# Gated delta rule and ternary FFN on 8 cores: stages of four heads over 512 tokens in place of chunks of 16 heads

## The diff under test

A stage is now four heads over the 512 tokens of a tile, so there are 32 stages, each with 16 units of projection and then four chunks of 128 tokens of the same four heads, which follow each other through one state. The units of a stage stay in SBUF (`kqb` in three copies, `vgb` in two); `ch_s` is gone. The decay rows are computed once per stage on 16 rows (chunk, head) instead of once per tile, with small transfers through HBM. The doubling levels of the chunks are laced with an offset of four steps. The mask product moves from GpSimd to VectorE; the subtraction after it stays on GpSimd. `W_o` is cast to bf16 in HBM during stages 20 to 27 and loaded by SyncE. In the second part SyncE issues the load of `x` for block tb + 2 ahead of the wait for block tb's result. At the start the constants are loaded ahead of the first weights.

```diff
-def schedule(NT1, NCH):
+def schedule(NT1):
+    NS = 4 * NT1
...
+    for s in range(NS):
+        ti, g = s // 4, s % 4
+        if g == 0:
+            dense.append((4.3, ("ab", ti, 0)))
+            dense.append((0.0, ("ga", ti, 0)))
+        for u in range(16):
+            i = s * 16 + u
+            if u == 8:
+                caps.append(len(dense))
+            if i + WR - 1 < NS * 16:
                 dense.append((0.0, ("wl", i + WR - 1)))
             dense.append((2.1, ("pj", i, 0)))
...
     def drive(us):
         owed[0] += us
         while pos[0] < len(dense) and owed[0] > 0:
+            if done[0] + 2 < NS and pos[0] >= caps[done[0] + 2]:
+                return
             owed[0] -= piece()
...
+    def levels(s):
+        def chain(c):
+            return [("mask", s, c), ("At", s, c)] + [("lev", s, c, lev) for lev in range(7)]
+
+        return laced(chain(0) + chain(2), [None] * LAG + chain(1) + chain(3))
+
+    def serial(s):
         L = []
...
-        L = [("dec", cc, g) for g in range(4)] if cc else []
-        L += [("R", cc, 0), ("R", cc, 1), ("w", cc, 0), ("R", cc, 2), ("w", cc, 1), ("o", cc, 0), ("S", cc, 0),
-              ("R", cc, 3), ("w", cc, 2), ("o", cc, 1), ("S", cc, 1), ("w", cc, 3), ("ss", cc, 0),
-              ("o", cc, 2), ("S", cc, 2), ("ss", cc, 1), ("o", cc, 3), ("S", cc, 3), ("ss", cc, 2), ("ss", cc, 3)]
-        return L
...
+        for c in range(4):
+            L += [("dec", s, c)] if s >= 4 or c else []
+            L += [("R", s, c), ("w", s, c), ("o", s, c), ("S", s, c)]
+            if c:
+                L.append(("ss", s, c - 1))
+        return L + [("ss", s, 3)]
...
     finish(0)
-    run(front(0) + levels(0), 1.35 * cost[0] / CPT)
...
+    run(front(0) + levels(0), cost)
+    for s in range(NS):
+        sr = serial(s)
+        if s + 1 < NS:
+            finish(s + 1)
+            if s == 0:
+                owed[0] = 6.0
+            f = front(s + 1)
+            lv = levels(s + 1)
+            tot = len(sr) + len(f) + len(lv)
+            run(laced(sr, f), cost * (len(sr) + len(f)) / tot)
+            run(lv, cost * len(lv) / tot)
         else:
-            run(s, us)
+            run(sr, cost)
...
-    ch_s = dram("ch_s", [NCH, 128, NF * 128], BF16, "Internal")
...
+    kqb = sb(ea, "kqb", [128, 3 * 4096], BF16)
+    vgb = sb(ea, "vgb", [128, 2 * 4096], BF16)
...
         x_load(0)
-        for i in range(WR - 1):
-            w_load(i)
         for dst, src in ((ident_b, c_ident), (mask_b, c_mask), (strict_b, c_strict), (oh_b, c_oh)):
             e.dma_start(out=dst[:, :], in_=src[:, :]).then_inc(s_cP, 16)
         e.dma_start(out=rows_b[:, :], in_=c_rows[:, 128:384]).then_inc(s_cP, 16)
+        for i in range(WR - 1):
+            w_load(i)
...
+            elif k == "mask":
+                _, s, c = it
+                G = 4 * s + c
+                w.wait_ge(s_ev["NW"], 2 * G + 2)
+                if G >= 2:
+                    w.wait_ge(s_ev["X"], at["X", G - 2, 6, 0] + 1)
+                e.tensor_tensor(tx_all(c)[:, :, 1, :], hd(araw[:, c * 512:(c + 1) * 512]),
+                                strict_b[:, :].unsqueeze(1).broadcast_to([128, 4, 128]), op.mult).then_inc(s_mask, 1)
...
             elif k == "R":
...
-                w.wait_ge(s_sbf, G - 3)
...
+                w.wait_ge(s_ev["em"], 4 * s + c + 1)
+                w.wait_ge(s_sbf, g_sbf(s, c))
...
+        x_load(1)
         for tb in range(NTB):
-            if tb + 1 < NTB:
-                x_load(tb + 1)
             if tb + 2 < NTB:
                 of_load(tb + 2)
+                x_load(tb + 2)
             w.wait_ge(s_o, tb + 1)
             e.dma_start(out=y_out[tb * 128:(tb + 1) * 128, :], in_=yv(tb)).then_inc(s_out[tb % 3], 16)
```

More of the change, by code:

```diff
@@ L65, in schedule @@
     ends = []
[L66 to L71, removed]
+    caps = []
+    for s in range(NS):
[8 more added lines that the diff above has]
+            if i + WR - 1 < NS * 16:
@@ L92, in schedule @@
[L92 to L100, removed]
+            if u == 1 and g == 0 and ti + 1 < NT1:
+                dense.append((0.0, ("x", ti + 1)))
+            if u == 2:
+                dense.append((0.0, ("gh", s)))
@@ L101, in schedule @@
+            if u == 9:
+                dense.append((0.0, ("pk", s)))
+                dense.append((0.0, ("pm", s)))
+            if u == 12:
+                dense.append((0.0, ("rl", s)))
+            if u == 13:
+                dense.append((0.3, ("ct", s)))
+            if 4 <= s < 12 and u % 2 == 1:
+                dense.append((0.0, ("f1", (s - 4) * 8 + u // 2)))
+            if s == 11 and u == 15:
                 dense.append((0.1, ("fa",)))
-            if ti in (3, 4) and f % 2 == 1:
-                dense.append((0.0, ("f2", (ti - 3) * 32 + f // 2)))
@@ L104, in schedule @@
-        dense.append((0.0, ("st", ti * 32 + 31)))
+            if 12 <= s < 20 and u % 2 == 1:
+                dense.append((0.0, ("f2", (s - 12) * 8 + u // 2)))
+            if 20 <= s < 28 and u % 8 == 4:
+                dense.append((0.0, ("wc", (s - 20) * 2 + u // 8)))
         ends.append(len(dense))
     dense.append((0.0, ("wo",)))
-    cost = [sum(c for c, _ in dense[(ends[t - 1] if t else 0):ends[t]]) for t in range(NT1)]
+    cost = sum(c for c, _ in dense[ends[3]:ends[7]]) / 4
     pos = [0]
@@ L109, in schedule @@
     owed = [0.0]
[L110 to L119, removed]
+    done = [0]
     def piece():
@@ L181, in emit, with laced @@
             x1 = fill("X", (G, lev, 1)) if 1 <= lev <= 4 else None
-            out.append(("lev", cc, g, lev, y, x0, x1))
+            out.append(("lev", s, c, lev, y, x0, x1))
         else:
-            _, cc, g = it
-            out.append((k, cc, g, fill(k, (4 * cc + g,))))
+            _, s, c = it
+            out.append((k, s, c, fill(k, (4 * s + c,))))
         if k == "o" and it[2] == 3:
-            done_o[0] += 1
-            loads()
-        return weight.get(k, 0)
+            done[0] += 1
+        return 1
     def run(steps, us):
-        n = sum(weight.get(s[0], 0) for s in steps)
-        for s in steps:
-            if emit(s):
+        n = sum(x[0] not in ("mask", "dec") for x in steps)
+        for x in steps:
+            if emit(x):
                 drive(us / n)
-    def zipped(a, b):
+    def laced(a, b):
         L = []
@@ L200, in zipped @@
             L += a[i:i + 1] + b[i:i + 1]
-        return L
+        return [x for x in L if x]
     finish(0)
-    run(front(0) + levels(0), 1.35 * cost[0] / CPT)
[L205 to L214, removed]
+    run(front(0) + levels(0), cost)
[10 more added lines that the diff above has]
+            run(lv, cost * len(lv) / tot)
         else:
-            run(s, us)
+            run(sr, cost)
     while pos[0] < len(dense):
@@ L362, in stage_a @@
     s_ev = {k: sem(f"{k}_ev") for k in kinds}
-    order, at = schedule(NT1, NCH)
-    NU = NT1 * NF
-    t0, t1, gc, lnb, lnk, lnq = (st[:, i * T1:(i + 1) * T1] for i in range(6))
-    def ci(i):
[L370 to L376, removed]
+    order, at = schedule(NT1)
@@ new lines, in stage_a, with unit_out @@
+    NS = 4 * NT1
+    NU = NS * 16
+    ga0, ga1, gsl, lsl = (ga[:, i * T1:(i + 1) * T1] for i in range(4))
+    gc, m1, m2, m4, em1 = (mst[:, i * 128:(i + 1) * 128] for i in range(5))
+    ee = mst[:, 640:768]
+    lnkq = mst[:, 768:1024]
+    def ci(i):
+        return (i // 16) * 12 + i % 16
+    def unit_out(i):
+        s, u = i // 16, i % 16
+        if u < 8:
+            b = (s % 3) * 4096 + u * 512
+            return kqb[:, b:b + 512]
+        b = (s % 2) * 4096 + (u - 8) * 512
+        return vgb[:, b:b + 512]
@@ new lines, in kq, with kq_all, kq_rhs, vg @@
+    def kq(s, z, hh, c):
+        b = (s % 3) * 4096 + z * 2048 + hh * 512 + c * 128
+        return kqb[:, b:b + 128]
+    def kq_all(s, c):
+        return kqb[:, (s % 3) * 4096:(s % 3 + 1) * 4096].rearrange(
+            "p (z h c t) -> p z h c t", z=2, h=4, c=4)[:, :, :, c, :]
+    def kq_rhs(s, hh, c):
+        return kq_all(s, c)[:, :, hh, :]
+    def vg(s, z, c):
+        return vgb[:, (s % 2) * 4096:(s % 2 + 1) * 4096].rearrange(
+            "p (z h c t) -> p z h c t", z=2, h=4, c=4)[:, z, :, c, :]
@@ L402, in sync_fn, with state, cslot, n_dec @@
+    def state(t, s):
+        return t[:, (s % 4) * 512:(s % 4 + 1) * 512]
+    def cslot(t, s, c):
+        b = (s % 2) * 2048 + c * 512
+        return t[:, b:b + 512]
+    def n_dec(s, c):
+        return 4 * s + c + 1 - min(s + 1, 4)
+    def g_sbf(s, c):
+        return 4 * s + c if c else 4 * s - 12
     def sync_fn(e):
@@ new lines, in sync_fn @@
+            elif k == "ga":
+                _, ti, z = it
+                w.wait_ge(s_gg, 2 * ti + z + 1)
+                for g in range(4):
+                    e.dma_start(out=gl_s[ti, g, z, :, :, :].rearrange("c h t -> h c t"),
+                                in_=(gsl, lsl)[z][4 * g:4 * g + 4, :].rearrange("h (c t) -> h c t", c=4)).then_inc(s_gls, 16)
+            elif k == "gh":
```

(168 more changed lines are left out.)

608 lines of the change are left out of this document (227 added, 381 removed).

## The program it belongs to

```python
# x: (8, 4096, 2048); 16 heads, key and value size 128
qkv = x @ W_qkv                                   # 2048 -> 6144
ab = x @ W_ab                                     # a (16), b (16), gate (2048)
a, bb, gate = split(ab, [16, 32])
qkv = silu(causal_depthwise_conv(qkv, conv_w))    # 4 taps
q, k, v = split(qkv, 3)
beta = sigmoid(bb) * 2.0
g = -exp(A_log) * softplus(a + dt_bias)
q = l2norm(q) * 128 ** -0.5 ; k = l2norm(k)
def step(S, inp):                                 # per head, along the tokens
    S = S * exp(g)
    delta = (v - k @ S) * beta
    S = S + outer(k, delta)
    return S, q @ S
o = scan(step) * silu(gate)
o = o * rsqrt(mean(o * o) + EPS) * o_norm_w
x = layernorm(x + o @ W_o)
# FFN: activations rounded to 8 bit by row, weights to -1, 0, 1 times alpha
x = layernorm(x + absmax_act(x) @ ternary(weight).T + bias)
```

## The kernel as it stood

| | |
|---|---|
| median of 3 runs | 5239.07 us (5224.05 to 5625.69) |
| the profiled execution | 5224.63 us, span 5223.1 us |
| TensorE matmul, busy | 4394.4 us (84%) |
| VectorE, busy | 2321.2 us (44%) |
| ScalarE, busy | 2468.6 us (47%) |
| GpSimd, busy | 1283.4 us (25%) |
| DMA | 639.45 MB, mean 122 GB/s |
| granted TensorE clock, slowest core | 0.938 |

### Its profile

The page is one execution under the profiler, slowest core; times in us unless marked ns, Lnnn a source line. Parts: engine busy times, 40 slices in busy tenths (PEclk is TensorE's granted clock), DMA queues, the critical chain, the costliest instruction groups (busy, mean ns, idle before and its releaser), DMA issues. The chain is left out here.

```text
span 5223.1 us, 85710 instructions; the slowest of 8 cores (5194.0 to 5223.1 us)
## 1 busy us (share of the span) xinstructions
PE 4394.4 (84%) x27414; PEld 2290.3 (44%) x27906; DVE 2321.2 (44%) x4328; ACT 2468.6 (47%) x4253; POOL 1283.4 (25%) x1369
## 2 busy tenths in 40 slices
PE   6979888878877888778988888988886689989998
PEld 2434444444444444444445444544544334444443
DVE  1204454445444544354445445444557733333333
ACT  2324545544555555555555555455544433333333
POOL 2203222322232223222332332233222211111111
PEclk9989999999998999899999999999997799999999
DMA  9988667656665676667656666656571032222221
GB/s 148 164 164 161 137 136 146 137 131 138 136 134 127 139 150 135 132 132 151 130 123 129 132 127 139 115 128 125 119 133 47 27 144 91 90 81 81 81 81 73
DMA packets 347263, 639.45 MB, mean 122 GB/s; under 512 B 35929, under 2 KB 241424, under 8 KB 333904
## 3 DMA queue, kind: packets, MB, share of 16 engines
q0 software_dynamic: 81744, 294.48, 34.8%
q1 hardware_dynamic: 265088, 339.46, 20.8%
HBM read 794.84 MB, written 133.43 MB: 178 GB/s over the span
## 5 line engine op out<-in xcount | busy, mean ns | idle before, releaser
L597 PE MATMUL pD<-wo_sb 128*128 128x512 bf16 x7872 | 1958.9, 392 | 105.4 <-ACT wo_sb L813 68.2
L597 PEld LDWEIGHTS pD<-wo_sb 128*128 128x128 bf16 x8192 | 775.7, 100 | 974.6 <-issue 258.8
L1041 DVE TENSOR_TENSOR txz<-pA,txz 128x512 bf16<-128x512 f32 x1024 | 640.8, 684 | 279.1 <-PE pA L712 276.9
L785 ACT ACTIVATE xp<-pA 128x512 bf16<-128x512 f32 x896 | 516.9, 596 | 478.6 <-PE pA L704 348.9
L498 POOL DMA_DIRECT2D wo_sb<-w_t x512 | 295.2, 577 | 1237.9 <-PE pD L597 1195.3
L1188 PE MATMUL psB<-tern_sb,qxT 128*128 128x512 bf16 x2005 | 462.0, 389 | 83.9 <-DVE qxT L1282 81.3
L523 POOL TENSOR_TENSOR sqb<-wo_sb 128x512 bf16<-128x512 bf16 x256 | 264.5, 1033 | 934.7 <-ACT wo_sb L813 850.1
L1165 PE MATMUL psA<-wo_sb,ofsb 128*128 128x512 bf16 x2000 | 450.3, 380 | 13.1 <-DMA ofsb<-of_s 10.4
L704 PE MATMUL pA<-xp,txz 128*128 128x128 bf16 x3072 | 314.1, 228 | 130.4 <-ACT xp L785 77.8
L712 PE MATMUL pA<-txz,xp 128*128 128x256 bf16 x2048 | 338.7, 281 | 56.3 <-ACT xp L785 56.1
L813 ACT ACTIVATE wo_sb<-pD 128x512 bf16<-128x512 f32 x384 | 229.2, 597 | 302.3 <-PE pD L612 195.3
(11 more groups left out here) (162 smaller groups left out, 5669.1 us busy)
## 6 DMA issues: line engine op xcount, KB each, us to landing
wo_sb<-w_t POOLq DMA_DIRECT2D x512, 512.0 KB, 6.4
ch_s<-wo_sb SPq DMA_DIRECT2D x256, 256.0 KB, 3.3
qc<-ch_s SPq DMA_DIRECT2D x32, 2048.0 KB, 9.4
wo_sb<-dg_s SPq DMA_DIRECT2D x336, 128.0 KB, 3.5
fw<-ffn_t SPq DMA_DIRECT2D x128, 256.0 KB, 4.3
xin<-x SPq DMA_DIRECT2D x32, 1024.0 KB, 7.0
y<-yb SPq DMA_DIRECT2D x32, 1024.0 KB, 4.9
wo_sb<-xT POOLq DMA_DIRECT2D x32, 512.0 KB, 10.2
```

The lines of the kernel that those rows point to most:

```text
L597: mm = e.matmul(pD[i % 2][:, :], wq[:, wl + kt * 128: wl + (kt + 1) * 128], xf[:, sl + kt * T1: sl + (kt + 1) * T1], start=kt == 0, stop=k ...
L785: return e.activation(dst, src, AF.Copy, bias=0.0, scale=1.0)
L1041: e.tensor_tensor(v[:, 2 * j:2 * j + 2, 0:2, :], pA[u[0]][:, :].rearrange("p (h z t) -> p h z t", h=2, z=2), v[:, 2 * j:2 * j + 2, 0:3:2, ...
```

## Measured

Slower: a run takes 3.8% more time than it did.

The changed kernel takes 5430.6 us (5427.4 to 5433.1), 1.0382 times the kernel before, with a 95% interval of 1.0368 to 1.0395. In some executions of these kernels the cores of one die run at a lower clock; only executions without that are compared here, and in them the kernel before takes 5224 to 5239 us.

What follows compares the result with a forecast made beforehand. The prediction took the kernel as bound for most of its time by a TensorE that is not full. Its sum was 5239 - 70 - 30 - 190 - 80 = 4869 us, put at 4820 with a better clock, range 4660 to 5000.

Steps and rivals of the forecast that it cites:

- I give back 2 us a stage: First part, state chain: R, w, S and the state copy follow in series through one shared state, costing 2 us a stage.
- net 6 us: First part, steady stretch: gain per stage from mask move and laced chains after the serial cost, over 31 stages: 190 us.
- the right way to lose: Steady stretch: serial chain plus queued VectorE evictions stall TensorE some 10 us more a stage, giving 5190 us; no separate chance.
- The mask: Steady stretch: moving the mask to VectorE, 0.47 busy, should take most of TensorE's 6.6 us wait a chunk.
- the lacing of the chains: Steady stretch: laced, offset chains were to help the remaining waits; no separate size given.
- The clock: Denser stretches: a better granted clock was to bring the summed 4869 us down to 4820 us.
- start and end together: Drain after the projections: about 70 us saved by moving work under projections; start: about 30 us of waits gone.
- The part with the FFN: Second part, 32 blocks: loading x a block earlier removes about 2.6 us of eviction waits each, 80 us.
- The traffic that was dropped: Chunk stores and reloads: removing them frees no time by itself, as DMA is only 0.63 busy in the steady stretch.
- the 190 us: Steady stretch: total gain forecast from 6 us net over 31 stages.

## Looking back

### Why the prediction was wrong

The prediction gave 4820 us (4660 to 5000); the kernel took 5430.6 us.

- **Main cause.** The order in which `schedule` writes the items costs more than the gain of the whole change. At the end of each of the 32 stages the projections that may stand beside the chain through the state are used up, so the last chunk's operations R, w and o wait for each other with TensorE idle; then the projections come as a burst, and the last two norms and the mask of the next stage queue on VectorE behind ScalarE. With only those items put elsewhere, the work and its engines the same (projections spread along the chain, the last two norms among the next doubling levels), the kernel took 5116 to 5121 us ("the order mended" below): 313 us less, and 2.1% less than the kernel before. Neither edit does it alone: spreading the projections gave 5341.8 us, moving the norms gave 5465.5 to 5471.5 us. Why the second loses by itself is not settled. It gained 6 us in a tile without FFN work and lost in the tiles where FFN weights are rounded (607 us each, against 590 and 584), where TensorE's wait for ScalarE's copies grew from 49 to 88 us in two tiles and ScalarE loaded its function tables 64 times a tile in place of 52.
- **The step that failed: "I give back 2 us a stage" for the serial chain, and with it "net 6 us" less in each of 31 stages.** In the seventh tile (four stages, no FFN work) TensorE waited 25.8 us for Rb, wb and the state's copy (what R, w and the state's update leave behind for the next link), 6.4 us a stage, where the kernel before waited 3.2 us for Rb in the tile. The prediction asked how long a link of the chain is and took for granted that projections stand beside it. A stage took 131 us against 119 us for a chunk, 12 us more where 6 less were forecast (525.4 and 477.0 us a tile, by 4); 8 of the 12 are TensorE's idle time. The prediction named the right way to lose (the serial chain "together with evictions waiting their turn on VectorE", 10 us more in each stage than its sum), gave all times less than 2% faster than the kernel before a chance of 0.07 together, and had it too small: by this tile the miss is 18 us a stage, some 560 us over 31 stages.
- **The mask.** Moving it to VectorE was to take most of 6.6 us a chunk. The wait grew instead, in the seventh tile from 18.2 to 32.5 us, all of it at the first mask of a stage: the product itself fell from 1.19 to 0.42 us, but it stood behind a norm. It wasn't a question of VectorE's load: with the mask back on GpSimd and nothing else changed the kernel took 5377.0 us, 54 us less, but with the order mended GpSimd was the worse place (5144 to 5148 against 5116 to 5121 us). The 6.6 us also came from a stretch in which FFN weights are prepared; in the tile without that work the wait was 4.6 us a chunk (18.2 by 4), so the gain to be had was smaller from the start. And a net gain of 6 us after 2 us given back needs 8 us; beyond the mask's 6.6 it was put down to the lacing of the chains, for which no row was named.
- **A term that was missing.** The decay rows are now worked once a stage instead of once a tile, 23 small operations that hold VectorE for 6.0 us. The prediction priced none of it. With the piece cut into six parts with evictions between them (and the rows stored later), the kernel with the mended order went from 5116 to 5121 down to 5012 to 5017 us: 101 us, 3 us a stage.
- **The clock.** It was expected to get better, and 49 us of the forecast have no other source. It got worse, 0.94 to 0.89 in the steady stretch; behind waits of 3.8 and 4.2 us TensorE is at its lower level, and eight projection matmuls take 3.62 us in place of 1.89. With the mended order one tile had 0.98, against 0.96 before the change.
- **Right, and close in size.** The stretch after the last projection is 179 us shorter (325 to 146), but the first tile's stretch, into which three stages of that work moved, ends 88 us later (468.0 against 379.8), though the constants came 14.5 us earlier and the 17.4 us wait for the load of chunks is gone. So start and end together gave 91 us, forecast 100. The part with the FFN fell by 96 us (1036 to 940; forecast 80), and TensorE's 76.6 us of waits there for VectorE's evictions, behind the load of x, are gone. The traffic that was dropped (639 to 514 MB) freed no time that can be seen, as forecast.
- **The sum.** The seven tiles between, from the second tile's gates to the last projection, took 3482 us and take 3877 us: 396 us more, where 190 less were forecast. Less the 91 and 96 us this is the 209 us between the two profiled executions. Of the 396 us the order mended takes back 295 (3583 us), and the rows cut into parts another 91 (3492 us). That still is 10 us more than before the change: of the 190 us nothing was gained in any run. In the seventh tile, 478.9 us in the best of them against 477.0, the waits for masks fell from 18.2 to 8.7 us and those for ScalarE's copies in the doubling levels from 15.7 to 0.4, but the waits for VectorE's evictions there rose from 4.0 to 33.5 us. What would take those away was not tried.

### What to carry to other kernels

When work is regrouped so that pieces that were independent follow each other through one state, look first at what the schedule puts between the links at the end of the group, not on average. Write the order out there, and read on each in-order engine what stands ahead of the operation that the chain needs next; a norm, or a run of small operations, that waits for another engine costs little in time of its own and holds up all that is behind it. Test such edits of the order together as well as one by one: here one gave 89 us, one lost 38, and both gave 313.

### What the runs showed of the hardware that was not expected

- The share of busy time said nothing of the harm. VectorE was 44% busy before and after, and it waited no less for ScalarE's norms in the good order than in the slow one; in the seventh tile, with the changed order and then with the projections spread and the norms later:

```profile
DVE ofst L1065 <- ACT rsb L872: 44.1, 15, 5.0
```

```profile
DVE ofst L1067 <- ACT rsb L874: 56.8, 16, 6.3
```

  What differs is which operation stands behind it.
- Small operations are dear by count: the 16x128 ones took 0.21 to 0.28 us each (a scan 0.41 us), against 0.69 us for an eviction of 128x512, so that 23 of them (6.0 us) cost nearly nine evictions. The page "VectorE: DVE Perf Modes" of the Trainium skill, section "The TRN2 errata — SBUF-src ops pay a fixed extra latency per instruction", says that many small tiles pay a fixed cost each; these durations agree: the same kind of cast on the decay rows took 0.41 us on 16x512 before the change, once a tile, and takes 0.21 us on 16x128, four times a tile.
